# Remainders on GpSimd made in four short instructions instead of one long one

### Which function is being tuned?

```python
for i in range(NUM_BLOCKS):                      # 4 layers, x is 4096 x 256
    residual = x
    q = x @ Wq[i] + bq[i]
    k = x @ Wk[i] + bk[i]
    v = x @ Wv[i] + bv[i]
    Q = jax.nn.elu(q) + 1.0
    K = jax.nn.elu(k) + 1.0
    KV = jnp.einsum('nsh,nsh->nh', K, v, precision='highest')
    Ksum = jnp.sum(K, axis=1)
    Z = 1.0 / (Q * Ksum[:, None, :] + 1e-06)
    V = Q * KV[:, None, :] * Z
    a = jax.nn.gelu(V @ Wo[i] + bo[i])
    a = jax.nn.gelu(a)
    x = _ln(a + residual, ln1_s[i], ln1_b[i])
    residual = x
    h = jax.nn.gelu(x @ W1[i] + b1[i])
    f = jax.nn.gelu(h @ W2[i] + b2[i])
    x = _ln(f + residual, ln2_s[i], ln2_b[i])
...
h = jax.nn.gelu(jnp.einsum('bsd,edh->besh', x, W1) + b1[None, :, None, :], approximate=False)   # 8 experts
out = jnp.einsum('besh,ehd->besd', h, W2) + b2[None, :, None, :]
y = jnp.einsum('bse,besd->bsd', gates, out)
```

### Which lines change?

The remainder of a part of the weights, that of a unit of x and the minus one of layer 0's queries become four GpSimd instructions each, over quarters of the same columns; only the last one signals. In the experts the same holds for the remainders of weights that GpSimd makes; those that VectorE makes through the same helper stay in one piece, as do the remainders at lines 609, 588 and 616 and those of the gated attention's weights.

```diff
@@ -509,7 +509,11 @@
             def split_rest(L, t):
                 src, at, n = part_of_rest(L, t)
                 pool.wait_ge(s["high_s"], PARTS * L + t + 1)
-                pool.tensor_tensor(wlo[:, at:at + n], src, whi[:, at:at + n].bitcast(F32), ALU.subtract).then_inc(s["low_s"], 1)
+                q = n // 4
+                for i in range(4):
+                    b = at + i * q
+                    e = pool.tensor_tensor(wlo[:, b:b + q], src[:, i * q:(i + 1) * q], whi[:, b:b + q].bitcast(F32), ALU.subtract)
+                e.then_inc(s["low_s"], 1)
 
             def norm_b(L, t):
                 pool.wait_ge(s["var_b"], g_of(L, t) + 1)
@@ -519,7 +523,10 @@
                 (a, w), (hi, lo) = units(L)[u], slot(u)
 
                 pool.wait_ge(s["xa_h_s"], g_of(L, u) + 1)
-                pool.tensor_tensor(lo[:, :, 0:w], xcur[:, :, a:a + w], hi[:, :, 0:w].bitcast(F32), ALU.subtract).then_inc(s["xa_l_s"], 1)
+                for c in range(KC):
+                    for b, r in ((0, w // 2), (w // 2, w)):
+                        e = pool.tensor_tensor(lo[:, c, b:r], xcur[:, c, a + b:a + r], hi[:, c, b:r].bitcast(F32), ALU.subtract)
+                e.then_inc(s["xa_l_s"], 1)
 
             def norm_in(t):
                 pool.wait_ge(s["in_var"], t + 1)
@@ -538,7 +545,10 @@
             def minus_one(u):
                 w, (e, _) = TILES[u][1], neg_of(0, "q", u)
                 pool.wait_ge(s["elu_q"], u + 1)
-                pool.tensor_scalar(e[:, :, 0:w], e[:, :, 0:w], -1.0, None, ALU.add).then_inc(s["minus_s"], 1)
+                for c in range(KC):
+                    for i, r in ((0, w // 2), (w // 2, w)):
+                        one = pool.tensor_scalar(e[:, c, i:r], e[:, c, i:r], -1.0, None, ALU.add)
+                one.then_inc(s["minus_s"], 1)
 
             def project(L, u):
                 if L:
@@ -1531,11 +1541,15 @@
             wait(eng, s["w2_mm"], q + 1 - R_HID)
             return eng.tensor_tensor(h_l[:, r, 0:w], hf[:, r, 0:w], h_h[:, r, 0:w].bitcast(F32), ALU.subtract)
 
-        def low(eng, n, k):
+        def low(eng, n, k, pieces=1):
 
             l = LOAD_OF[n]
             eng.wait_ge(s["split_hi"], 2 * l + k + 1)
-            return eng.tensor_tensor(w_l[:, half(n), HALVES[k]], raw[l % R_RAW][:, HALVES[k]], w_h[:, half(n), HALVES[k]].bitcast(F32), ALU.subtract)
+            q = (HALVES[k].stop - HALVES[k].start) // pieces
+            for i in range(pieces):
+                at = slice(HALVES[k].start + i * q, HALVES[k].start + (i + 1) * q)
+                e = eng.tensor_tensor(w_l[:, half(n), at], raw[l % R_RAW][:, at], w_h[:, half(n), at].bitcast(F32), ALU.subtract)
+            return e
 
         last_of = lambda name, c: m.prm[:, (LAYERS - 1) * LCOLS + LAYER_COLS[name] + c:(LAYERS - 1) * LCOLS + LAYER_COLS[name] + c + 1]
         close_rows = m.f2[:].rearrange("p c n -> p (c n)").rearrange("p (b d) -> p b d", d=D)
@@ -1592,10 +1606,10 @@
                 deviation(pool, m, rstd[t], veps[t], WINDOW_TILES[t][1]).then_inc(s["rs"], 1)
 
             normal(A)
-            low(pool, 0, 1).then_inc(s["split_last"], 1)
+            low(pool, 0, 1, 4).then_inc(s["split_last"], 1)
             pool.wait_ge(s["close_var"], 1)
             deviation(pool, m, m.rstd_b, m.veps_b, T).then_inc(s["close_rs"], 1)
-            low(pool, 1, 1).then_inc(s["split_last"], 1)
+            low(pool, 1, 1, 4).then_inc(s["split_last"], 1)
             for n, (e, t) in enumerate(STEPS):
                 if n == 3:
                     normal(B)
@@ -1610,8 +1624,8 @@
                         rest(pool, n * HC + c).then_inc(s["hl_first"], 1)
                 if SPLIT_FIRST <= n + 1 < NSTEPS and n + 1 not in HELD:
                     if t == B:
-                        low(pool, n + 1, 0).then_inc(s["split_first"], 1)
-                    low(pool, n + 1, 1).then_inc(s["split_last"], 1)
+                        low(pool, n + 1, 0, 4).then_inc(s["split_first"], 1)
+                    low(pool, n + 1, 1, 4).then_inc(s["split_last"], 1)
                 if n in GLA_STEPS:
                     pool.wait_ge(s["gla_hi"], GLA_STEPS.index(n) + 1)
                     pool.tensor_tensor(m.gla_l[:, gla_share(n)], m.raw_gla[:, gla_share(n)], m.gla_h[:, gla_share(n)].bitcast(F32), ALU.subtract).then_inc(s["gla_lo"], 1)
```

### Where does the old version spend its time?

The page is one execution under the profiler, slowest core; times in us unless marked ns, Lnnn a source line. Parts: engine busy times, 40 slices in busy tenths (PEclk is TensorE's granted clock), DMA queues, the critical chain, the costliest instruction groups (busy, mean ns, idle before and its releaser), DMA issues. The chain is left out here.

```text
span 1439.2 us, 24009 instructions; the slowest of 8 cores (1433.2 to 1439.2 us)
## 1 busy us (share of the span) xinstructions
PE 1353.2 (94%) x7341; PEld 1162.5 (81%) x7341; DVE 928.7 (65%) x1795; ACT 919.3 (64%) x1526; POOL 730.6 (51%) x576
## 2 busy tenths in 40 slices
PE   8988999999989999999989999999998999997898
PEld 7768888888878888878878888878896888776797
DVE  5877778844777778735587787635742667666531
ACT  5876686576876775666876766657535676647221
POOL 4754555646535455555535555565534684323711
PEclk9999999999999999999999999999979999998899
DMA  5210000000200000000100000200040333230000
GB/s 164 82 37 1 1 1 1 1 1 8 57 25 1 1 1 1 1 1 15 56 19 1 1 1 1 73 2 23 8 143 2 126 138 97 89 117 5 0 1 15
DMA packets 13970, 47.59 MB, mean 33 GB/s; under 512 B 1284, under 2 KB 3212, under 8 KB 11288
## 3 DMA queue, kind: packets, MB, share of 16 engines
q1 hardware_dynamic: 13848, 46.07, 10.0%
HBM read 45.52 MB, written 0.55 MB: 32 GB/s over the span
## 5 line engine op out<-in xcount | busy, mean ns | idle before, releaser
L609 POOL TENSOR_TENSOR h_l<-hf,h_h 128x512 fp32r<-128x512 f32 (+3 forms) x232 | 274.6, 1197 | 154.9 <-ACT h_h L800 154.9
L797 ACT ACTIVATE hf<-ps,prm 128x512 f32<-128x512 f32 (+3 forms) x232 | 148.3, 639 | 227.6 <-PE ps L1012 126.3
L1006 PE MATMUL ps<-x_h,whi 128*128 128x512 f32 (+3 forms) x464 | 178.9, 388 | 11.7 <-ACT h_h L800 7.0
L1007 PE MATMUL ps<-x_h,wlo 128*128 128x512 f32 (+3 forms) x464 | 170.9, 371 | 0.0
L1042 PE MATMUL ps<-h_h,whi 128*128 128x512 f32 (+3 forms) x464 | 170.4, 370 | 0.0
L1043 PE MATMUL ps<-h_h,wlo 128*128 128x512 f32 (+3 forms) x464 | 169.6, 368 | 0.0
L1329 DVE RECIPROCAL V<-V 128x512 f32<-128x512 f32 (+3 forms) x50 | 150.4, 3014 | 6.9 <-POOL V L582 2.5
L800 ACT ACTIVATE h_h<-ps,prm 128x512 fp32r<-128x512 f32 (+3 forms) x232 | 147.2, 634 | 0.0
L1046 PE MATMUL ps<-h_l,whi 128*128 128x512 f32 (+3 forms) x464 | 133.6, 369 | 4.6 <-POOL h_l L609 4.6
L1012 PE MATMUL ps<-x_l,whi 128*128 128x512 f32 (+3 forms) x464 | 129.8, 371 | 0.9 <-DVE x_l L1362 0.8
L231 POOL TENSOR_TENSOR rstd_b<-veps_b,minus_half 128x4 f32<-128x4 f32 (+2 forms) x38 | 54.3, 1428 | 113.6 <-DVE veps_b L219 84.5
(11 more groups left out here) (384 smaller groups left out, 3450.0 us busy)
## 6 DMA issues: line engine op xcount, KB each, us to landing
xcur<-in_wmoe SPq DMA_DIRECT2D x9, 1024.0 KB, 5.1
stage_b<-in_wl SPq DMA_DIRECT2D x16, 320.0 KB, 3.0
wide<-in_wmoe SPq DMA_DIRECT2D x5, 1024.0 KB, 4.9
stage_b<-in_wl SPq DMA_DIRECT2D x16, 256.0 KB, 2.7
xcur<-in_wf SPq DMA_DIRECT2D x4, 1024.0 KB, 7.0
stage_a<-in_wl SPq DMA_DIRECT2D x3, 768.0 KB, 5.6
x<-in_x SPq DMA_DIRECT2D x4, 512.0 KB, 4.0
gate_tiles<-gate_rows SPq DMA_DIRECT2D x1, 2048.0 KB, 11.7
```

Of the source, the lines that this page charges most:

```text
L609: pool.tensor_tensor(h_l[:, n % R_HH, 0:w], hf[:, n % R_HF, 0:w], h_h[:, n % R_HH, 0:w].bitcast(F32), ALU.subtract).then_inc(s["h_l_s"], 1)
L797: act.activation(hf[:, n % R_HF, 0:w], ps[:, n % R_BANK, 0:w], ACT.Gelu_apprx_tanh, bias=vec(L, "b1", n))
L1006: pe.matmul(ps[:, n % R_BANK, 0:w], wh, x_h[:, r, k, 0:w], start=k == 0, stop=False)
L1007: pe.matmul(ps[:, n % R_BANK, 0:w], wl, x_h[:, r, k, 0:w], start=False, stop=False)
```

### What were the times without the change?

| | before |
|---|---|
| median of 3 runs | 1450.22 us (1438.74 to 1460.29) |
| the profiled execution's own time | 1441.0 us |
| its span (slowest core) | 1439.2 us |
| TensorE matmul busy | 1353.2 us (94%) |
| TensorE weight load busy | 1162.5 us (81%) |
| VectorE busy | 928.7 us (65%) |
| ScalarE busy | 919.3 us (64%) |
| GpSimd busy | 730.6 us (51%), 576 instructions |

### What was expected?

The prediction took TensorE to bound the kernel, with GpSimd's remainders mattering only where TensorE waits for one. Its terms, +10 - 6 = +4 us, gave about 1454 us, no change, with a range of 1440 to 1470 us.

### Did it help?

Change in run time: +0.39%.

Over 20 runs of each, the kernel with the change took 1447.67 us (median) and the kernel before 1443.57 us. The ratio of the undisturbed runs is 1.0039, with a 95% interval from 1.0022 to 1.0056: the change costs about 5.6 us (0.0039 x 1441 us), from 3 to 8 us. Its profiled execution took 1449.68 us, 8.7 us more than the one of before.

What follows compares the result with a forecast made beforehand.

Steps and rivals of the forecast that it cites:

- +10 us of longer GpSimd work on the path: Layers and experts: split remainders lengthen GpSimd's work where TensorE waits, 3 us in the experts, the rest in the layers.
- -6 us of freed VectorE: Sum of f and x, line 1172: shorter GpSimd instructions let VectorE in sooner, a gain of 6 us.
- The +4 us: Whole kernel: +10 us of GpSimd work less 6 us gained on VectorE, about 1454 us, no change.
- the cost of a split: GpSimd's split remainders and minus-ones: each gains three fixed costs of some 330 ns, about 1 us; about 94 us more on GpSimd.
- the denominators: Each of four layers: denominators stand behind two split remainders on GpSimd, 1 us lost in each.
- the last unit of x: Three layers: the last unit's remainder of x is used at once, 1 us lost in each.
- The experts' loss: Experts: GpSimd, busy 44.60 of 60.00 us, gains some 8 us, of which 3 us count as lost.
- the slower rival of 1484 us: Experts: GpSimd falls behind TensorE, each of 20 split remainders adds 1.5 us; slower by over 2% had chance 0.06.

### Why was the prediction right in its time, and wrong in its places?

The forecast was 1454 us and no change, as +10 us of longer GpSimd work on the path and -6 us of freed VectorE. Measured were 1447.67 us and +5.6 us (3 to 8 us). The 1454 us stood on 1450.22 us for the kernel before, the median of three runs; over 20 runs that kernel took 1443.57 us, which is why 1454 us lies above the measured time though the loss was larger than forecast. The +4 us fits better than its terms do: the stages of the profiled execution show 8.0 us lost in the layers and 2.2 us in the experts, and 3.4 us won by VectorE. That +10 met them is in part luck, since the cost of a split was put at twice what it was and a chain of instructions was left out.

**The main cause.** The kernel became 5.6 us slower because GpSimd's instructions stand on chains that TensorE waits for, and cutting them made them longer. In layer 0's projection each unit's minus one and remainder of x stand on a chain, ScalarE's exponential, GpSimd's minus one, GpSimd's remainder of x, TensorE, and in layer 3's projection the last units' remainders stand directly behind others on GpSimd. TensorE started the first matmuls behind layer 0's projection 3.7 us later; with only the minus-ones back in one instruction, on another chip, that was 1.0 us. Layer 3's projection cost 2.9 us; with one part of the weights moved behind the remainders that TensorE needs there, and the short instructions kept, 0.3 us.

**The cost of a split was too high.** The prediction took a fixed cost of 330 ns for each instruction more, from the means at 512 and 640 columns, and 94 us in all. GpSimd's busy time grew by 48.1 us. A remainder of 1024 columns went from 2.39 to 2.81 us, 0.14 us for each instruction more, and a minus one from 3.33 to 3.88 us, 0.18 us each. The mean at 512 columns held one instance of 1.75 us, beside 1.29 us for the common one, which began while a cast of VectorE was still running; that made the slope too flat (1.93 ns a column; 1.29 and 1.57 us give 2.19) and left too much for the fixed cost (330 ns instead of 170).

**The share on the path was too small in layer 0.** The prediction counted 1 us for the denominators in each of four layers and 1 us for the last unit of x in three; it put nothing on the minus-ones. Layers 0 to 3 cost 8.0 us against its 7, but 3.7 of them lay in layer 0 and 1.4 in layers 1 and 2 together, where the prediction had 3 to 4; no run took the denominators' share apart. The missed step is the consumer behind the direct one: no TensorE wait names the minus one, VectorE waits for it (5.8 us before and 8.2 us after, in four units), and VectorE's next results are late for TensorE, as the next remainder of x on GpSimd is. In the second half of layer 0's projection the parts add up: 1.1 us for two longer minus-ones, 0.9 us for two longer remainders of x and 0.4 us for the weights between them make the 2.4 us of the whole change.

**The clock was left out; on most cores it cost time in layer 3 and none in layer 0.** In layer 0 TensorE waited 2.7 us on every core. The granted clock fell behind it on four, and that cost nothing on three of them (and 1.2 us on the fourth), as GpSimd's last remainder was not ready earlier anyway: it ended at 89.94 us and TensorE started on it at 90.09 us, 0.15 us later, as before. In layer 3 TensorE waited 1.9 to 2.0 us; the two cores whose clock stayed up lost 1.9 us, the six others 3.4 to 3.5 us. There the clock cost 1.5 us.

**The experts' loss was sized about right.** It was put at 3 us; in the first window and just behind it 2.2 us were lost with the whole change and 1.8 us with the experts alone. GpSimd did not become the limit (46.54 of 60 us busy against 42.51 on the same core before), so the slower rival of 1484 us did not come about.

**VectorE's gain came, in another place.** The prediction gave 6 us for the sum of f and x (line 1172), which looked held up at 1926 ns. It stayed at 1926 ns. The prediction took GpSimd's work beside it to be the remainders of hidden blocks (line 609); the trace shows others, which aren't split either. Of the 18 sums of this shape on core 0 before, 11 begin while GpSimd makes a remainder for the attention (line 588) and three while it makes one of the next layer's weights (line 616). Two of them, each below the instruction of GpSimd beside it:

```profile
293.55 1.29 POOL L588 TENSOR_TENSOR v_l<-V,v_h 128x512 fp32r<-128x512 f32 x1 [2.94 <-ACT v_h L749]
294.67 1.25 DVE L1172 TENSOR_TENSOR f<-f,x 128x1024 f32<-128x1024 f32 x1 [2.32 <-ACT f L658]
...
323.08 3.47 POOL L616 TENSOR_TENSOR wlo<-stage_a,whi 128x1536 fp32r<-128x1536 f32 x1 [4.09 <-ACT whi L822]
324.20 3.43 DVE L1172 TENSOR_TENSOR f<-f,x 128x1024 f32<-128x1024 f32 x1 [3.18 <-ACT f L658]
```

All 14 end 1.08 us behind the end of GpSimd's instruction, whatever its length; the four with nothing beside them take 1.21 to 1.23 us. So the sum is held up, as the prediction had guessed, but by instructions that the change left whole. That cutting those would help was not tried.

The gain came in the experts' second window: 3.4 us between two matmuls, and 3.4 to 3.5 us in every kernel that split those remainders and in no other (3.0 us on the two cores whose clock had not fallen there before). There a VectorE instruction that takes 0.69 us alone took 2.54 us while a 2.99 us GpSimd instruction ran, and 0.91 us beside short ones. The Trainium skill's page "SBUF — State Buffer", section "SBUF: two separate sides", has the rule: a VectorE instruction with two inputs in SBUF and a GpSimd instruction share a port pair, and whichever starts first holds it to its end, where GpSimd's instruction reads SBUF. By that rule the trace agrees: both inputs of that instruction lie in SBUF, it started second, and it ended 0.56 us behind the end of the one on GpSimd. That is 0.13 us less than its own 0.69 us, so a small part of it was done before the other had ended.

### What carries over to other kernels?

Cutting a long GpSimd instruction lets VectorE in sooner and costs GpSimd 0.14 to 0.18 us per cut here, so cut only those beside which a VectorE instruction that TensorE needs is seen to be held up; here that was the second window of the experts, where 3.4 us were won. Even with those alone cut, the kernel as a whole was not shown to be faster (ratio 1.0003, from 0.9982 to 1.0025). For an engine that works in order, follow each consumer one step further than TensorE's own waits: the minus-ones appeared in none of them, and with them left whole, layer 0 lost 1.0 us instead of 3.7 us. Where the work is on time in one stage and late in another, the order of the queue can give back nearly all that longer instructions cost, as in layer 3 (2.6 of 2.9 us). And before time is charged to a lower clock, look whether the next wait would have held the engine anyway.

### What did the runs show of the hardware?

The same wait was followed by the lower clock on some cores and not on others. In layer 0, behind 2.7 us of waiting, it fell on four of eight cores: TensorE then started 512-column matmuls every 0.43 us instead of every 0.23 us for about 2 us. In layer 3, behind 1.9 to 2.0 us, it fell on six of eight, and in the kernel with whole minus-ones, behind the same wait, on three of eight. VectorE's short instructions can be held as well: one of 4 columns (line 219) took 2.24 us while GpSimd made a remainder of weights of 2.40 us, on core 0 before, where the median of its line is 0.17 us:

```profile
1143.30 2.24 DVE L219 TENSOR_SCALAR veps_b<-mv_b 128x4 f32<-128x4 f32 x1
```

```profile
1143.11 2.40 POOL L1538 TENSOR_TENSOR we_l<-wide,we_h 128x1024 fp32r<-128x1024 f32 x1
```

Why so small an instruction is held was not tried.
